# A state-space scan: which engine forms B*dt*x, and when TensorE's small passes run

### What does this kernel compute?

```python
# L1_conv, one direction (the other runs on the flipped tokens; both are added)
dbl = xc @ x_w.T
dt, Bm, Cm = jnp.split(dbl, [DT_RANK, DT_RANK + D_STATE], axis=-1)
dt = jax.nn.softplus(dt @ dt_w.T + dt_b)
A = -jnp.exp(A_log)
dA = jnp.exp(dt[..., None] * A)                      # [B, L, 128, 16]
dBx = dt[..., None] * Bm[:, :, None, :] * xc[..., None]
def step(h, inp):
    dA_t, dBx_t, C_t = inp
    h = dA_t * h + dBx_t
    y = jnp.einsum('bds,bs->bd', h, C_t)
    return (h, y)
...
y = jnp.swapaxes(ys, 0, 1) + xc * D
y = y * jax.nn.silu(z)
return y @ out_w.T
```

### What does the change do?

Four of the B products are formed by ScalarE, eight by VectorE (ten before), four by GpSimd (six before). For ScalarE's four, tokens lie on partitions: TensorE turns dt*x once a chunk in eight 128x128 blocks, ScalarE copies it, forms each product as eight activations with a scale for every partition, and TensorE turns the product back into `p_u` in eight transposes. B with tokens on partitions comes from eight small matmuls a chunk. The additions of x*D and of the forward result to `p_y` move from slot 0 to slots 8 to 11, several steps of the next chunk move by a slot or two, and the three DMAs of B's parts are issued by the sync engine in place of ScalarE. The ring of B rows has two buffers (three before), the ring of decays four (five before).

```diff
-C_RING, B_RING, DECAY_RING = 4, 3, 5
-DECAY_AHEAD, INJECT_AHEAD, LAG_SUM = 3, 2, 4
-BY_G = (2, 5, 7, 10, 13, 15)
-BY_V = tuple(s for s in range(16) if s not in BY_G)
+C_RING, B_RING, DECAY_RING, TURN_RING = 4, 2, 4, 2
+DECAY_AHEAD, INJECT_AHEAD, SCALE_AHEAD, LAG_SUM = 3, 2, 3, 4
+BY_V = (0, 1, 4, 7, 8, 11, 13, 15)
+BY_A = (3, 5, 9, 12)
+BY_D = tuple(sorted(BY_V + BY_A))
+BY_G = tuple(s for s in range(STATES) if s not in BY_D)
...
+        bT, dtxT = sb("bT", [128, 2, BLOCKS, STATES]), sb("dtxT", [128, BLOCKS, INNER])
+        sT = sb("sT", [128, TURN_RING, BLOCKS, INNER])
...
+            def columns_b(m, par):
+
+                pe.wait_ge(r_copied, m + 1)
+                for j in range(BLOCKS):
+                    ins = nc.tensor.matmul(p_p[:, j * STATES:(j + 1) * STATES], lhsT=xc[:, par, j * Q:(j + 1) * Q],
+                                           rhs=k["bc"][:, 0:STATES], start=True, stop=True)
+                ins.then_inc(bt_made, 1)
+
+            def turn_x(m, par):
+
+                pe.wait_ge(dtx_done, m + 1)
+                for j in range(BLOCKS):
+                    ins = nc.tensor.transpose(p_p[:, j * Q:(j + 1) * Q], dtx[:, par, j * Q:(j + 1) * Q], c.ident[:, :])
+                ins.then_inc(x_turned, 1)
+
+            def turn_in(n, par, s):
+
+                r = BY_A.index(s)
+                pe.wait_ge(scaled, n * NA + r + 1)
+                need(pe, scanned, n * U + s - 1)
+                for j in range(BLOCKS):
+                    ins = nc.tensor.transpose(p_u[s % 2][:, j * Q:(j + 1) * Q], sT[:, (par * NA + r) % TURN_RING, j, :], c.ident[:, :])
+                ins.then_inc(turned_in, 1)
...
-                if s == 0:
-                    if back:
-                        need(pe, y_gated, n)
-                        pe.wait_ge(y_loaded, 16 * (n + 1))
-                        for hf in halves:
-                            ins = nc.tensor.matmul(p_y[:, hf], lhsT=c.ident[:, :], rhs=yf[:, hf], start=True, stop=False)
-                        ins.then_inc(y_joined, 1)
-                    else:
-                        need(pe, y_taken, 2 * n)
-                    for hf in halves:
-                        nc.tensor.matmul(p_y[:, hf], lhsT=k["dg"][:, :], rhs=xc[:, par, hf], start=not back, stop=False)
+                if s == 0 and back:
+                    need(pe, y_gated, n)
+                elif s == 0:
+                    need(pe, y_taken, 2 * n)
                 pe.wait_ge(read, n * U + s + 1)
                 for hf in halves:
                     ins = nc.tensor.matmul(p_y[:, hf], lhsT=c.ident[:, :], rhs=hc[:, s % RING, hf],
-                                           start=False, stop=(s == U - 1))
+                                           start=(s == 0), stop=(s == U - 1))
                     if s == U - 1 and not hf.start:
                         ins.then_inc(half_summed, 1)
                 ins.then_inc(summed, 1)
 
+            def add_input(hf):
+
+                def step(n, par, last):
+                    nc.tensor.matmul(p_y[:, hf], lhsT=k["dg"][:, :], rhs=xc[:, par, hf], start=False, stop=False)
+                return step
...
+            def add_forward(hf):
+
+                def step(n, par, last):
+                    pe.wait_ge(y_loaded, 16 * (n + 1))
+                    ins = nc.tensor.matmul(p_y[:, hf], lhsT=c.ident[:, :], rhs=yf[:, hf], start=False, stop=False)
+                    if hf.start:
+                        ins.then_inc(y_joined, 1)
+                return step
...
                 pe.wait_ge(y_gated, m + 1)
-                pe.wait_ge(dt_done, NC if last else m + 3)
-                pe.wait_ge(dtx_done, NC if last else m + 3)
+                pe.wait_ge(xt_taken, NC if last else m + 3)
...
+                if ms in BY_A and not (last and s == U - 1):
+                    turn_in(m, mpar, ms)
...
-            prepare = [(0, convolve(a)), (0, convolve(b)), (2, in_out(a)), (3, in_out(b)),
-                       (5, step_size(a)), (6, step_size(b))]
+            prepare = [(0, convolve(a)), (1, convolve(b)), (2, in_out(a)), (3, in_out(b)),
+                       (4, columns_b), (6, step_size(a)), (6, step_size(b)), (13, turn_x)]
             if back:
-                run(pe, unit, prepare, [(13, project)], [(4, gate_in(a)), (4, gate_in(b))])
+                run(pe, unit, prepare, [(14, project)],
+                    [(5, gate_in(a)), (5, gate_in(b)), (8, add_input(a)), (9, add_input(b)), (10, add_forward(a)),
+                     (11, add_forward(b))])
             else:
-                run(pe, unit, prepare)
+                run(pe, unit, prepare, own=[(8, add_input(a)), (9, add_input(b))])
...
-            def load_flat(m, par):
-                act.wait_ge(r_stored, 16 * (m + 1))
-                need(act, remained, m)
-                src = rows[bass.ds(m, 1), 0:STATES, :].rearrange("a r (b t) -> (a r b) t", t=FLAT)
-                nc.scalar.dma_start(flat[:, :], src).then_inc(f_loaded, 16)
+            def take_columns_b(m, par):
+                act.wait_ge(bt_made, m + 1)
+                nc.scalar.copy(bT[:, par, :, :].rearrange("p j s -> p (j s)"), p_p[:, 0:BLOCKS * STATES]).then_inc(bt_taken, 1)
+
+            def take_turned_x(m, par):
+                act.wait_ge(x_turned, m + 1)
+                need(act, scaled, NA * m)
+                nc.scalar.copy(dtxT[:, :, :].rearrange("p j d -> p (j d)"), p_p[:, :]).then_inc(xt_taken, 1)
+
+            def scale(n, par, s):
+                r = BY_A.index(s)
+                if r == 0:
+                    act.wait_ge(bt_taken, n + 1)
+                    act.wait_ge(xt_taken, n + 1)
+                need(act, turned_in, n * NA + r + 1 - TURN_RING)
+                for j in range(BLOCKS):
+                    ins = nc.scalar.activation(sT[:, (par * NA + r) % TURN_RING, j, :], dtxT[:, j, :], ACT.Copy,
+                                               scale=bT[:, par, j, s:s + 1])
+                ins.then_inc(scaled, 1)
...
-            def store_parts(m, par):
-                act.wait_ge(lowest, m + 1)
-                dst = split[bass.ds(m, 1), :, :, :].rearrange("a k s (b t) -> (a s b) k t", t=FLAT)
-                nc.scalar.dma_start(dst, parts[:, :, :]).then_inc(p_stored, 16)
...
-            def load_parts(m, par):
-                act.wait_ge(p_stored, 16 * (m + 1))
-                need(act, b_made, NV * (m - 1))
-                src = split[bass.ds(m, 1), :, :, :].rearrange("a k s t -> (a k s) t")
-                nc.scalar.dma_start(bcs[:, par, :], src).then_inc(p_loaded[par], 16)
...
+                m, mpar, ms = after(n, par, s + SCALE_AHEAD)
+                if ms in BY_A and not (last and s + SCALE_AHEAD >= U):
+                    scale(m, mpar, ms)
...
-            prepare = [(1, silu_x), (4, bc_rows), (5, load_flat), (6, part_high), (7, softplus_relu), (7, softplus_abs),
-                       (8, softplus_exp), (8, softplus_one), (8, softplus_log), (9, part_middle), (11, store_parts),
-                       (11, take_dt), (12, load_parts)]
+            prepare = [(1, silu_x), (4, bc_rows), (5, take_columns_b), (7, part_high), (7, softplus_relu),
+                       (7, softplus_abs), (8, softplus_exp), (8, softplus_one), (8, softplus_log), (9, part_middle),
+                       (11, take_dt), (14, take_turned_x)]
...
-            run(pool, unit, [(7, part_rest), (9, linear_and_log), (10, part_low)])
+            run(pool, unit, [(8, part_rest), (9, linear_and_log), (10, part_low)])
...
+                if s in BY_D:
+                    r = BY_D.index(s)
+                    dve.wait_ge(v_decayed, n * ND + r + 1)
+                    if s in BY_A:
+                        dve.wait_ge(turned_in, n * NA + BY_A.index(s) + 1)
+                    else:
+                        dve.wait_ge(v_injected, n * NV + BY_V.index(s) + 1)
                     decays, inputs = dA[:, r % DECAY_RING, :], p_u[s % 2][:, :]
...
-                [(LAG_SUM - 1, gate), (14, add_x)] if back else [])
+                [(LAG_SUM - 1, gate), (15, add_x)] if back else [])
...
+            def load_flat(m):
+                sp.wait_ge(r_stored, 16 * (m + 1))
+                need(sp, remained, m)
...
-                    if s == 10 and back and not last:
-                        load_y(n + 1)
+                    if s == 3 and back and not first:
+                        load_y(n)
...
+                    if s == 8 and not last:
+                        load_flat(n + 1)
+                    if s == 13 and not last:
+                        store_parts(n + 1)
+                    if s == 14 and not last:
+                        load_parts(n + 1)
...
```

More of the change, by code:

```diff
@@ L939 @@
 FLAT = STATES * TC // 128
+BLOCKS = TC // Q
 def state_space_stage(nc, c, W, y_scratch, rows, nd, split):
@@ L1072, in scan_direction @@
     U = STATES
-    NV, NG_ = len(BY_V), len(BY_G)
+    NV, NG_, NA, ND = len(BY_V), len(BY_G), len(BY_A), len(BY_D)
     with ExitStack() as ctx:
@@ L1111, in scan_direction @@
```

(70 more changed lines are left out.)

### What did one profiled run look like?

The page is one execution under the profiler, slowest core; times in us unless marked ns, Lnnn a source line. Parts: engine busy times, 40 slices in busy tenths (PEclk is TensorE's granted clock), DMA queues, the critical chain, the costliest instruction groups (busy, mean ns, idle before and its releaser), DMA issues. The chain is left out here.

```text
span 2966.1 us, 34800 instructions
## 1 busy us (share of the span) xinstructions
PE 2497.7 (84%) x7800; PEld 1190.2 (40%) x7800; DVE 2318.3 (78%) x2487; ACT 1576.8 (53%) x2784; POOL 2084.2 (70%) x1166
## 2 busy tenths in 40 slices
PE   7899999957468988889889858899889889988598
PEld 7666666624322323323323223333333333336422
DVE  4366666560659999999999939998999899895499
ACT  6466666543655655555656446555555555545221
POOL 3133333230359999999999949999999999995155
PEclk6699999969779999999999889999999999997599
DMA  3000000000256777777777637776766676660022
GB/s 60 8 9 9 9 9 9 6 1 0 59 167 223 243 244 237 247 235 240 246 236 241 227 124 235 219 236 216 229 226 222 221 225 224 218 211 17 13 54 47
DMA packets 177295, 437.72 MB, mean 148 GB/s; under 512 B 65638, under 2 KB 70219, under 8 KB 177228
## 3 DMA queue, kind: packets, MB, share of 16 engines
q1 hardware_dynamic: 139340, 420.19, 44.5%
q10 hardware_dynamic: 37888, 16.79, 2.1%
HBM read 404.40 MB, written 24.12 MB: 144 GB/s over the span
## 5 line engine op out<-in xcount | busy, mean ns | idle before, releaser
L1443 POOL TENSOR_TENSOR sb_hc<-sb_h,sb_cc 128x1024 f32<-128x1024 f32 x256 | 599.7, 2360 | 61.8 <-PE sb_py L1232 56.2
L1443 POOL TENSOR_TENSOR sf_hc<-sf_h,sf_cc 128x1024 f32<-128x1024 f32 x256 | 595.8, 2347 | 11.5 <-DVE sf_h L1521 8.2
L1232 PE MATMUL sf_py<-sf_hc,ident 128*128 128x512 f32 x1024 | 533.1, 655 | 0.6 <-POOL sf_hc L1443 0.6
L1232 PE MATMUL sb_py<-sb_hc,ident 128*128 128x512 f32 x1024 | 519.5, 638 | 0.0
L572 POOL TENSOR_TENSOR ar_sc<-ar_sc,ar_mx 128x512 f32<-128x512 f32 x128 | 154.7, 1208 | 356.6 <-DVE ar_mx L513 356.6
L1521 DVE TENSOR_TENSOR_SCAN sf_h<-sf_dA,sf_state,sf_pu 128x1024 f32<-128x1024 f32 x160 | 375.4, 2346 | 19.1
L1521 DVE TENSOR_TENSOR_SCAN sb_h<-sb_dA,sb_state,sb_pu 128x1024 f32<-128x1024 f32 x160 | 375.2, 2345 | 17.1
L1232 PEld LDWEIGHTS sf_py<-sf_hc,ident 128*128 128x128 f32 x1024 | 197.0, 205 | 269.3 <-issue 239.8
L1232 PEld LDWEIGHTS sb_py<-sb_hc,ident 128*128 128x128 f32 x1024 | 187.3, 196 | 241.0 <-issue 232.0
L1501 DVE TENSOR_TENSOR sb_pu<-sb_pu,sb_dtx 128x1024 f32<-128x1024 f32 x160 | 193.9, 1212 | 52.7 <-PE sb_pu L1212 52.7
L1436 POOL TENSOR_TENSOR sb_dbx<-sb_dtx,sb_bb 128x1024 f32<-128x1024 f32 x96 | 226.5, 2359 | 3.3 <-DVE sb_dtx L1482 3.3
(11 more groups left out here) (294 smaller groups left out, 4594.6 us busy)
## 6 DMA issues: line engine op xcount, KB each, us to landing
sf_cc<-rows_scratch SPq DMA_DIRECT2D x256, 512.0 KB, 4.4
sb_cc<-rows_scratch SPq DMA_DIRECT2D x256, 512.0 KB, 4.4
sf_bb<-rows_scratch SPq DMA_DIRECT2D x96, 512.0 KB, 5.4
sb_bb<-rows_scratch SPq DMA_DIRECT2D x96, 512.0 KB, 5.4
sf_n<-n_scratch SPq DMA_DIRECT2D x32, 258.0 KB, 5.4
sb_n<-n_scratch SPq DMA_DIRECT2D x32, 258.0 KB, 5.3
y_scratch<-sf_yo SPq DMA_DIRECT2D x16, 512.0 KB, 6.1
sb_yf<-y_scratch SPq DMA_DIRECT2D x16, 512.0 KB, 5.1
```

The lines of the kernel that those rows point to most:

```text
L1232: ins = nc.tensor.matmul(p_y[:, hf], lhsT=c.ident[:, :], rhs=hc[:, s % RING, hf], start=False, stop=(s == U - 1))
L1443: nc.gpsimd.tensor_tensor(hc[:, s % RING, :], h[:, s % RING, :], cc[:, s % C_RING, :], ALU.mult).then_inc(read, 1)
```

### How fast was the old version?

| | us |
|---|---|
| median of 3 runs | 2962.28 (2960.48 to 2964.68) |
| the profiled execution | 2967.89, its span 2966.1 |
| VectorE busy | 2318.3 (78%) |
| GpSimd busy | 2084.2 (70%) |
| TensorE matmul busy | 2497.7 (84%) |
| ScalarE busy | 1576.8 (53%) |

### What was predicted before the run?

GpSimd was taken to bound forward, TensorE's additions to hold GpSimd up backward, with TensorE the limit there after the change. 16 x 2.3 + 16 x 2 = 69 us gained, less about 10 for starts: 2903 us, between 2860 and 2970.

### Did it help?

Run time went down by 1.5%.

The changed kernel takes 2919.85 us (median of 4 runs, 2907.32 to 2923.91) beside 2963.48 us before: a ratio of 0.985 with a 95% interval of 0.982 to 0.988. The profiled execution took 2923.91 us.

A forecast was written before the change was run, and what follows sets the result against it.

The forecast's parts named there:

- Dealing out the slot 0 passes and freeing ScalarE from DMA waits: On TensorE and ScalarE: spreading slot 0's additions and moving DMA issue away help TensorE a little; no size given.
- GpSimd loses 56.2 us waiting for TensorE's additions: Backward scan before the change: GpSimd's groups and their idle time give about 59 us a chunk.
- Products off GpSimd and VectorE: Two products off each engine a chunk: GpSimd left 50.1 us, VectorE about 50; forward chunk expected at 52.5 us.
- the 54.8 that was added up from durations: Forward, old kernel: 22 GpSimd products of 2.35 us and some 3.2 us of small steps a chunk.
- TensorE was to become the limit backward: Backward scan: TensorE at about 57 us a chunk becomes the limit and takes back much of the gain.
- The 6 us of added passes: TensorE, net a chunk: 40 transposes (5.5 us) and 8 small matmuls added, two spreads lost.
- TensorE's 57 us a chunk: Backward: the TensorE time expected to set the chunk's length after the change.
- ScalarE's share: 32 blocks and a copy add some 11 us to 31.16 of 52 us: about 44, fits with little slack.
- the 0.30 us: ScalarE: price of each 128x128 block, taken from the nearest row; 32 blocks a chunk.
- TensorE's clock: Clock theory, raised in a follow-up run: a busier TensorE keeps its granted clock at 1.00, making the changed kernel faster.
- Two longer starts: Two longer starts cost about 10 us in total, taken off the 69 us gained.
- The way to the other side that was named: TensorE and ScalarE hand over turned products late, scans wait: 1 us more a chunk, 2995 us; slower had 0.18.

### Why the number was right and its main reason wrong

**What the measured gain is.** The kernel fell from 2963.5 to 2919.9 us. The cause is one part of the change: TensorE no longer adds x*D and the forward result at the start of a chunk's additions (in slot 4, ahead of state 0's) but in slots 8 to 11. With that alone put into the old kernel it takes 2921.4 us (ratio 0.983, 0.979 to 0.988); with that alone undone in the new kernel it takes 2989.3 us, slower than the old one (1.008, 1.005 to 1.010). In the old kernel TensorE ran the forward result, x*D, the first addition and z's projection in one piece of 7.2 us once a backward chunk, and the next spread of B reached VectorE 3.36 us late. That wait summed to 52.7 us over the 16 backward chunks and is 2.7 us with the additions moved; the backward scan became 48.2 us shorter. Which of the two additions matters more was not tried.

**"Dealing out the slot 0 passes and freeing ScalarE from DMA waits help it a little."** This step of the prediction failed: it was put at "a little" and is the whole of the backward gain. The first half is worth 3.0 us a backward chunk in the old kernel (57.6 to 54.6) and 3.6 in the new (58.8 to 55.1). The wait that shows it stood in the trace, in the very row that was read for the price of a product, as 3.36 us ahead of it; it was used for the 1.23 us and not for the wait. The reading "GpSimd loses 56.2 us waiting for TensorE's additions" had named TensorE as the one that ends the wait, but took it for a load spread over the chunk and not for one burst: in the chunk read, the waits of 1.21 and 1.92 us stand right behind that piece. For the second half no gain is seen: with all steps moved, the DMAs too, and no new product, the old kernel takes 54.6 us a chunk forward and 54.8 backward; with the additions alone moved it takes 53.8 and 54.6. With the new products in and the additions at the start of the chunk's, it takes 2987.8 us with ScalarE issuing B's DMAs and 2989.3 with the sync engine. The other moves were not tried apart from one another.

**Products off GpSimd and VectorE were to gain 2.3 us a chunk forward.** Forward the mechanism is right. With all steps moved, adding the products takes 54.6 us a chunk to 52.7. Against the old kernel with the additions moved, the whole change gains 1.1 us forward (53.8 to 52.7). There GpSimd was busy for 790.00 of 790 us with 22 products a chunk. Its period of 53.8 us is 1.0 under the 54.8 that was added up from durations. The recorded spans of successive GpSimd products overlap: starts lie 2.31 us apart (1499.81, 1502.12 and 1504.43 us in the old kernel) where the spans are 2.34 and 2.35, which by an estimate makes 0.8 of that 1.0 over 22 products. So the start of this term was too high. Alone, with the additions in one piece, the products were no gain: the old kernel with products but without the moved additions and DMAs takes 2987.8 us.

**TensorE was to become the limit backward and take back much of the gain.** It does become the limit, and takes back all that the products give there: moving the steps without the products gives 54.8 us a backward chunk, and the products don't shorten it (55.1). The 6 us of added passes were well sized: five turns at 1.04 us and 1.85 us for B's columns, less two spreads of 0.60, make 5.9. But TensorE's 57 us a chunk was too much: it is busy for 53.3 us of 55.1 (802.15 of 830 us), 2.3 more than in the old kernel (51.0). The granted clock rose from 0.96 to 1.00 at the same time; by an estimate, 0.04 of a chunk of 57.6 us gives 2.3 us of the missing 3.6. ScalarE's share was sized right as well. It was forecast at 44 of 54.8 us, 80%, and is 611.38 of 790 us, 77%. That a product took 2.44 us for eight blocks, 0.305 each, as forecast, is luck in part: the 0.30 us was the length of one record of another operation, a cast, while the record of one scaled block is 0.387 us, and only their overlap brings eight to 2.44.

On ScalarE the Trainium skill, "ScalarE: Activation LUTs", section "Rules for kernel authors", budgets about 0.3 us for an ACTIVATE, with a bias of one value for each partition, plus 0.83 ns an element. For a block of 128 elements that is an estimate of 0.41 us by that page. The trace agrees for one record (median 0.387 us; here the scale, not the bias, has one value for each partition), but eight in a row take 2.44 us and not eight times that.

On the turns the Trainium skill, "TensorE: Matmul & The Clock Gate", section "Part 4: PE-mode transpose", gives some 275 ns for a 128x128 transpose in one kernel (the figure beside it, for the transpose by itself, is for bf16). The trace agrees for one record (median 273 ns, float32 here), while eight in a row take 1.04 us, as they overlap.

**TensorE's clock is not the cause.** The granted clock rose from 0.93 and 0.96 (forward, backward) to 1.00 in the changed kernel. The old kernel with the additions moved has 0.94 and 0.98 and is as fast, and the changed kernel with the additions put back has 0.98 and 0.99 and is slower than the old one. The Trainium skill, "TensorE: Matmul & The Clock Gate", section "What's actually happening", has the clock gated by how busy TensorE has been. The traces agree in part: the fuller TensorE of the changed kernel has 1.00, but with passes of zero weights added to the old kernel TensorE was as busy forward (737.77 of 790 us beside 734.97) and had 0.95. The higher clock pays for part of the added passes, as said above; that it is worth time beyond this is not shown.

**Two longer starts were to cost 10 us.** The two starts cost 2.9 us together (1.0 and 1.9).

**Why the total still fitted.** Forecast were 59 us less, 37 forward and 32 backward, minus 10. Backward the forecast took a chunk from about 59 us to 57; it was 57.6 and became 55.1, so both ends were too high and the difference came out near, for another reason than the one given. The traces have 23.5 forward, 39.0 backward, 2.9 for the starts, 13.5 lost in stages with the same code and 2.0 at the end of the scan, 44.1 in all. The start of the forward scan lay between 807.8 and 822.1 us in the profiled executions of all kernels here, so such a share comes and goes without the change. Errors of both signs nearly cancelled, which is luck.

**The way to the other side that was named**, scans that wait for turned products handed over late, did not happen in the changed kernel. It happened where ScalarE's four products all came from VectorE and GpSimd kept six (3044.2 us): scans waited 37.9 us for turned products between 1810 and 2640 us. With the additions back in one piece (2989.3 us) TensorE waited 34.7 us for ScalarE's products in the same stretch, but scans only 1.7 us for turned ones; VectorE's loss was again the spreads of B, 94.9 us.

### What carries over to other kernels?

Where an in-order engine feeds another slot by slot, look for its longest unbroken run of work ahead of a hand-over, not only for its busy share: here a run of 7.2 us held VectorE up for 3.4 us once a chunk, on an engine with idle slots, and moving four matmuls of it, without removing any, gave 48 us. When a change joins such a move with a transfer of load between engines, time both apart, for the transfer without the move was a loss here, and the move alone was as fast as both. A wait printed beside an instruction once a chunk, times the number of chunks, would have been a good forecast here (16 waits, 52.7 us; gained 48.2).

### What did the runs show that was not expected?

- A TensorE pass put into slots where the engine idles is not free: 15 added passes a backward chunk, for which TensorE was busy 6.0 us more, cost 3.4 us, and the granted clock went only from 0.96 to 0.97.
- With ScalarE's four products all taken from VectorE (six left to it, six on GpSimd) the backward chunk was the slowest of all kernels here, 61.8 us, with the granted clock down to 0.91 in the backward stretch. After TensorE had sat idle for 3.91 us the output projection took 3.65 us where it took 1.89 us in the changed kernel, and the next spread and addition ran at that lower level too:

```profile
2326.19 3.65 PE L1284 MATMUL sb_pp<-ss_wout,sb_yo 128*128 128x64 f32 x16 [3.91 <-issue]
2329.76 1.03 PE L1243 MATMUL sb_pu<-sb_bcs,ss_sel 48*128 48x512 bf16 x2
2330.72 3.78 PE L1256 MATMUL sb_py<-sb_hc,ident 128*128 128x512 f32 x4
2330.83 1.23 DVE L1554 TENSOR_TENSOR sb_pu<-sb_pu,sb_dtx 128x1024 f32<-128x1024 f32 x1 [4.68 <-PE sb_pu L1243]
```
